# Other banks for the maxima, a cubic step in the root, one more expert and one product moved off VectorE, new orders

## What was changed

- The maxima of the scores (stage m) are computed in banks BM and BO, no longer in S0 and BM. The stacks use BM and the values BO.
- The reciprocal root of the norms takes one cubic step and one quadratic step, no longer three quadratic ones; VectorE's instructions of the root with its scaling are 9 in place of 11. A constant factor is left to gg.
- Experts 1, 3, 5 and 6 are weighted by ScalarE, where 2, 4 and 6 were; GpSimd adds one more result per group.
- The product of the keys with gq*gk is made by GpSimd, no longer by VectorE.
- The scale of the second attention goes into its projection; a small VectorE instruction on the maxima falls away.
- All lists of ORDER and UNREAD are new. UNREAD's counts sum to 140, where they summed to 183.

```diff
-SIDE = (2, 4, 6)
-UNREAD = {1: 4, 2: 3, 4: 4, 5: 3, 7: 4, ... 115: 3, 121: 4, 124: 4}
+SIDE = (1, 3, 5, 6)
+UNREAD = {1: 4, 2: 3, 4: 4, 5: 3, 8: 4, ... 108: 4, 115: 4, 116: 4}
...
+CUBIC = 0.375
...
     "pe": (
-        "wwwdnnnnmmaaaanannmmnaaamamaaaaamanmnanaaamnamaaaaaamamanmnmbnbaaambaamabaamaabmaaabnambaabambaanbmmnanaaadm",
-        "dmdmmbmbdmdmbaambaadmcdcmbdccacbacabccaabcaccaabnaccaccabaccaccaccamcacadccaccmdcdmcccmccbmcdcmbcdmcccabanca",
...
+        "wwwdnnnnmmamamaanaannmnmamaaaaamaaaaamaaanananmnaamamabaabmamaabaaambaanbanmnabmaaabnabababnmnanmdmadmambdab",
+        "daadbmaaabaadcbamccacabdcaadbcmacbaacbancacccbcacccmcccaccamcaccmccdacdbaadcbmccmncccbacmdcccbacadbaaccccamc",
...
# TensorE, stage m
-                take(S0, max_done, g, 2 * t + c + 1)
                 take(BM, max_done, g, 2 * t + c + 1)
-                for psum, part in ((S0, 2 * c), (BM, 2 * c + 1)):
+                take(BO, max_done, g, 2 * t + c + 1)
+                for psum, part in ((BM, 2 * c), (BO, 2 * c + 1)):
...
# GpSimd, stage n
+                elif name == "k_g":
+                    pool.wait_ge(kr_done.sem, kr_done.at(g))
+                    if g == 0:
+                        pool.wait_ge(head_done.sem, 1)
+                    k3 = kb[0:SC, 0:n, :].rearrange("p t (h d) -> p (t h) d", h=H)
+                    pool.tensor_tensor(k3, k3, gg_s[0:SC, :].unsqueeze(1).broadcast_to([SC, n * H, HD]), ALU.mult)\
+                        .then_inc(kf_done.sem, 1)
...
# GpSimd, stage c
-                    if i == 3:
-                        pool.wait_ge(sum_done.sem, sum_done.at(g, 1))
+                    if i >= 3:
+                        pool.wait_ge(sum_done.sem, sum_done.at(g, i - 2))
...
# VectorE, the root
-                if i == 1:
+                if i == 1 or i == 5:
                     return dve.tensor_tensor(root, v, y, ALU.mult)
-                if i % 2 == 0:
-                    return dve.scalar_tensor_tensor(out=r, in0=root, scalar=-0.5, in1=y, op0=ALU.mult, op1=ALU.mult)
-                if i < 7:
-                    dve.scalar_tensor_tensor(out=root, in0=r, scalar=1.5, in1=root, op0=ALU.add, op1=ALU.mult)
+                if i == 2:
+                    return dve.tensor_tensor(r, root, y, ALU.mult)
+                if i == 3:
+                    return dve.scalar_tensor_tensor(out=root, in0=r, scalar=-10.0 / 3.0, in1=r, op0=ALU.add, op1=ALU.mult)
+                if i == 4:
+                    return dve.scalar_tensor_tensor(out=y, in0=root, scalar=5.0, in1=y, op0=ALU.add, op1=ALU.mult)
+                if i == 6:
+                    return dve.scalar_tensor_tensor(out=r, in0=root, scalar=-0.5 * CUBIC ** 2, in1=y, op0=ALU.mult, op1=ALU.mult)
                 return dve.scalar_tensor_tensor(out=y, in0=r, scalar=1.5, in1=y, op0=ALU.add, op1=ALU.mult)
...
# VectorE, stage n
-                    cn.mark(dve.tensor_tensor(k3, k3, rk, ALU.mult))
-                elif name == "k_g":
-                    cn.meet()
-                    gg = gg_s[0:SC, :].unsqueeze(1).broadcast_to([SC, nh, HD])
-                    dve.tensor_tensor(k3, k3, gg, ALU.mult).then_inc(kf_done.sem, 1)
+                    dve.tensor_tensor(k3, k3, rk, ALU.mult).then_inc(kr_done.sem, 1)
...
# VectorE, stage m
-                                  pa[:, S0:BM + 1, 0:4 * SC].rearrange("p b (h k) -> p b h k", h=4), AX.X, ALU.max,
+                                  pa[:, BM:BO + 1, 0:4 * SC].rearrange("p b (h k) -> p b h k", h=4), AX.X, ALU.max,
...
# VectorE, stage d
-                    cd.mark(dve.tensor_reduce(nmax1[:, 0:n], pd[:, 0:n * SC].rearrange("p (t k) -> p t k", t=n), AX.X,
-                                              ALU.max, negate=True))
-                elif name == "nmax":
-                    cd.meet()
-                    dve.tensor_scalar(nmax1[:, 0:n], nmax1[:, 0:n], D ** -0.5, None, ALU.mult).then_inc(nmax1_done.sem, 1)
+                    dve.tensor_reduce(nmax1[:, 0:n], pd[:, 0:n * SC].rearrange("p (t k) -> p t k", t=n), AX.X,
+                                      ALU.max, negate=True).then_inc(nmax1_done.sem, 1)
```

More of the change, by code:

```diff
@@ L41 @@
 E, I = 8, 256
-SIDE = (2, 4, 6)
-UNREAD = {1: 4, 2: 3, 4: 4, 5: 3, 7: 4, 8: 4, 9: 4, 10: 4, 11: 4, 12: 4, 18: 4, 19: 4, 22: 3, 23: 4, 24: 4, 29: 3, 30: 4, 33: 2, 35: 3, 39: 4, 40: 4, 46: 4, 47: 3, 49: 3, 50: 4, 53: 2, 55: 4, 57: 3, 60: 4, 62: 2, 64: 4, 70: 3, 71: 4, 73: 2, 76: 2, 80: 4, 81: 4, 87: 2, 89: 3, 92: 3, 93: 3, 95: 4, 96: 4, 97: 3, 99: 4, 105: 4, 106: 4, 108: 1, 110: 2, 112: 4, 114: 2, 115: 3, 121: 4, 124: 4}
+SIDE = (1, 3, 5, 6)
+UNREAD = {1: 4, 2: 3, 4: 4, 5: 3, 8: 4, 9: 4, 10: 4, 11: 3, 13: 4, 15: 4, 25: 3, 27: 3, 28: 3, 30: 3, 32: 4, 34: 3, 36: 3, 38: 3, 40: 3, 48: 4, 49: 3, 51: 4, 53: 4, 57: 2, 60: 4, 62: 4, 66: 3, 67: 2, 72: 3, 77: 2, 81: 4, 86: 2, 88: 4, 90: 4, 91: 4, 94: 3, 98: 2, 100: 3, 102: 2, 108: 4, 115: 4, 116: 4}
 TAIL = 3
@@ L49 @@
 RSQRT_SEED = 1597463007.0
+CUBIC = 0.375
 WSCALE = 64.0
-LINKS_N, LINKS_B, LINKS_D = 13, 8, 7
+LINKS_N, LINKS_B, LINKS_D = 12, 8, 6
 S1, S0, BM, BO, PB = range(5)
@@ L68 @@
     "sp": (
-        "nnmnnmmnmnmmmnmnnannmmmmannnnbbbbmmdmmbnbbbannmmmndmbbnbabnnmmmncmdbbnbcnnbnammnmmndbcbbbanmmnmmdbcnbbnbnamm",
-        "ndmmnbnbbabmnmnndmmcnbbbbnamnmnmcmdbbbbmmnnmmncadcnbbbbmmnmamnndnnbbbbcmmmnamnndbbbbmnmcmnmandbnbnbcbmnmmnma",
-        "dcnbbbbadbbbbcdbdbbbcacc",
+        "nnnmmmnnamnnmmmmnmnmnnnmmbnbabbnnmmmanmdnbbbbnnmmmbmbbndabnmmndncnambbbmbdmncbnnnbbnbammcmmnbnbbabnmdmmdmnca",
+        "bnmnmbbbmnncambdbmnbnbmnmmndmncnbnambbbmmnmmdcbnbnnbbnmacabnmbnbnbmdnmncmnmbmdnmabnbbmcamnnmnbbnbbmdambcdmbb",
@@ L72 @@
+        "mbnncmdnmbbbbdcabbdbbccc",
     ),
     "pe": (
-        "wwwdnnnnmmaaaanannmmnaaamamaaaaamanmnanaaamnamaaaaaamamanmnmbnbaaambaamabaamaabmaaabnambaabambaanbmmnanaaadm",
-        "dmdmmbmbdmdmbaambaadmcdcmbdccacbacabccaabcaccaabnaccaccabaccaccaccamcacadccaccmdcdmcccmccbmcdcmbcdmcccabanca",
-        "annbccdmccccdbcacdccbaacbaacaccabccabnaccacccabaccacccaccmacccdaaccaccdmcdmcccmccbmcdccmbdmcccabancaannbcdmc",
-        "ccccbdcacdccbaacbaacacccbacabnaccacccabaccaccaccccamccaadccaccdmcdmcccmccbmccdmcbdmcccabancaannbccdmccccdbca",
@@ L78 @@
[L78 to L87, removed]
@@ L88 @@
-        "ccccccbccccccccccdccdccdccccdccdccccccccdccdccccccccccccccccccccccccccccccccccccccccccccccc",
+        "wwwdnnnnmmamamaanaannmnmamaaaaamaaaaamaaanananmnaamamabaabmamaabaaambaanbanmnabmaaabnabababnmnanmdmadmambdab",
+        "daadbmaaabaadcbamccacabdcaadbcmacbaacbancacccbcacccmcccaccamcaccmccdacdbaadcbmccmncccbacmdcccbacadbaaccccamc",
+        "bcaacbaadcmbmccbacmdccacabcnancacnaadcmdccamcdcmacdcaccaabcccdbcmaccaccbadaacbcaccaccbcadccbacdcbccncbmccbcc",
+        "acccamcabacacnannacdmcdccadmccamcdcmccbcmcbccacadcbaacdccabcacccccbadcaacdbcccacbcmacbacacbncmcccaccbmaccacc",
@@ new lines @@
+        "canaccannacdmcdccadcmcacmdcmccbcmccbcacadcbcaadccabcacccccbadcaacdbcccacbmccabaccabccmnccaccbamccacccanaccan",
+        "nacdmcdccadcmaccmdccmccbccmbcacadccbaadccabcacccccbadcaacdbcacccbmccabaccabcmncccaccbmaccacccanaccannacdmcdc",
+        "cadcmcacmdccmcbcmccbcacadccbaadccabcacccccbadcaaccdbccacbmcacbaccabcncmcccacbaccmacccanaccannacdmcdccadcmcam",
+        "cdccmcbccmcbcacadcaabcdcacbccaccccbadccaadbcacccbmaccbaccabcmcncccacbamccacccanaccannacdcmdccadcmcamcdccmcbc",
+        "mccbcacadcbacadccabccaccccbadcaacdbccaccbmaccbaccabccmncccacbamccacccanaccannacdmcdccadcmcamcdccmcbcccmbcaca",
@@ new lines @@
+        "dcabacdccabccaccccbadcaacdbcccacbcamcbaccabcmcnccaccbaccamcccanaccannacdmcdccadcmcamcdccmcbcmccbcacadcabacdc",
+        "acbccaccccbadcaacdbcccacbcmacbaccabcmcncccacbaccmacccanaccannacdmcdccadcmcamcdccmcbcmccbcacadcabadccacbcccac",
+        "ccbadcaacdbccaccbmaccbaccabcmcnccaccbaccmacccanaccannacdcmdccadcmcamcdccmcbcmccbcacadcbacadccabccaccccbadcac",
+        "adcbccacbmcacbaccabccmdccacbamcccaccacadaccadcmdcccaccdcamccmccbaabdcaaccabcmaccacdbaccccdcbcccccmcbcacdbcma",
+        "cbcmaccbacaaccacbacacaccaccadcdccdcccccdcccbdbccccccbccccccbccccccbccdcccbccdcbcccbcccbdccccccbccccccccccccc",
@@ L89 @@
+        "cccccdccccdccdcccccdcccdccccccccccdcccccdcccccccccccccccccccccccccccccccccccccccccccccccccc",
     ),
     "act": (
[L91 to L99, removed]
@@ L100 @@
-        "dabdccabacacabccabacncbnnaccaccacaccacccacdcdcbccdcbccbcdcbcbaccabacbaccabcdbabadacdbcacabcacbcabcacaccaccac",
-        "acaccbacadcbadbccbcdccbacbdccbacbabacabccaadcbdcabdccbcbccccccccccdccdcbccdcbccdbccbcbccccbcccbccbcdbccbcdcd",
-        "bccbccccbccbcccccccccccdcccdcccdccdccccccccdcccdcccccccccccccccccccccccccccccccc",
+        "wwwwdnnnnnnaaaanannnaaaaananaaaaanannnaabaabanbanabababababanbbannabaabnbannbnanndabdabdbadbababaabadbcbacba",
+        "ccabcaddbaabcacbncnnccacccccacaccacbcdacdbadbcccbncbacbcdcbacbabaccbccacabacabdcbacbdccacaccannnadcdcacdcabc",
@@ new lines @@
+        "acdcbccadbcacbnacbcanbabcabcccbacbadccbccdbncbccccbaccacaaannncdcdcacdccabcdcbcbccacbadbcacnbcabccabccnbadbc",
```

(56 more changed lines are left out.)

1 line of the change is left out of this document (added).

## The program it belongs to

```python
# x: (64, 128, 128), ctx: (64, 120, 128)
q = rms_norm((x @ Wq + bq).reshape(B, S, 16, 8), gq)       # first attention, x after a layernorm
k = rms_norm((ctx @ Wk + bk).reshape(B, Sc, 16, 8), gk)
out = softmax(q @ k.T / sqrt(8)) @ v
x = x + out @ Wproj + bproj
...
h = silu(conv1d(bit_linear(x, w1)))                         # feed-forward, x after a layernorm
x = x + bit_linear(h, w2)
...
bf = x @ w1_w.T + w1_b                                      # second attention, x after a layernorm
attn = softmax(bf @ ctx.T / sqrt(128))
x = x + concat(x_norm, attn @ ctx) @ w2_w.T + w2_b
...
affinity = softmax(x @ gate_w)                              # experts, x after a layernorm
out_e = (silu(x @ Wg[e]) * (x @ Wu[e])) @ Wd[e]             # e in 0..7
x = x + sum_e affinity[:, e] * out_e
```

## The kernel as it stood

| | before |
|---|---|
| time, median of 3 runs | 1197.34 us (1196.81 to 1197.93) |
| time of the profiled execution | 1196.35 us |
| its span | 1194.5 us |
| TensorE matmul busy | 1119.1 us (94%) |
| VectorE busy | 957.8 us (80%) |
| ScalarE busy | 833.9 us (70%) |
| GpSimd busy | 695.4 us (58%) |

### Its profile

How to read it: one execution, slowest core, us unless ns; L and a number is a source line. 1 busy time by engine, 2 the same in 40 slices (tenths; PEclk the granted TensorE clock), 3 DMA queues, 4 the chain that set the end, 5 groups by cost and what they waited for, 6 DMA issues and landing times.

```text
span 1194.5 us, 27343 instructions
## 1 busy us (share of the span) xinstructions
PE 1119.1 (94%) x10131; PEld 790.7 (66%) x10131; DVE 957.8 (80%) x2426; ACT 833.9 (70%) x1749; POOL 695.4 (58%) x893
## 2 busy tenths in 40 slices
...
GB/s 195 57 75 29 70 18 74 20 33 71 5 106 18 68 10 81 39 25 78 15 80 10 76 10 72 56 17 78 6 71 10 76 9 55 10 28 10 27 11 9
DMA packets 157299, 54.03 MB, mean 45 GB/s; under 512 B 130416, under 2 KB 156528, under 8 KB 156784
## 3 DMA queue, kind: packets, MB, share of 16 engines
...
## 4 chain that ended last, share of the span: by engine, by line
PE 70%; DVE 12%; ACT 8%; POOL 5%; issue 3%; DMA 1%; SPq 0%; POOLq 0%; DVEq 0%; ACTq 0%
PE py L756 16%; PE pg L746 4%; PE pu L746 4%; PE pu L748 3%; PE pu L747 3%; PE pg L748 3%; PE pg L747 3%; PE pa L605 3%; PE pb L652 3%; PE pa L595 2%; DVE q_st L1196 2%; PE pa L569 2%; ACT probs L831 2%; PE pa L612 2%; POOL xn L942 2%
## 5 line engine op out<-in xcount | busy, mean ns | idle before, releaser
L987 POOL TENSOR_TENSOR moe<-moe 128x512 f32<-128x512 f32 x256 | 326.6, 1283 | 215.8 <-ACT moe L917 108.7
L756 PEld LDWEIGHTS py<-wd_s,moe 128*128 128x128 f32 x1856 | 232.8, 191 | 38.0 <-issue 10.1
L756 PE MATMUL py<-wd_s,moe 128*128 128x128 f32 x1856 | 254.0, 280 | 3.3 <-ACT side L913 2.9
L1345 DVE SCALAR_TENSOR_TENSOR moe<-tg,pg 128x512 f32<-128x512 f32 x232 | 157.3, 678 | 49.8 <-ACT tg L901 48.0
L901 ACT ACTIVATE tg<-pg 128x512 f32<-128x512 f32 x232 | 139.5, 601 | 52.3 <-PE pg L748 50.1
L831 ACT ACTIVATE probs<-pa 120x512 f32<-120x512 f32 x256 | 139.0, 599 | 31.8 <-PE pa L595 31.6
L1196 DVE TENSOR_REDUCE q_st<-pa 128x8 f16<-128x960 f32 x128 | 147.9, 1156 | 15.0 <-PE pa L569 14.6
L917 ACT ACTIVATE moe<-pu 128x512 f32<-128x512 f32 x232 | 139.5, 601 | 9.6 <-PE pu L748 5.7
L746 PE MATMUL pg<-x4h,wg_h 128*128 128x512 f16 x232 | 88.9, 383 | 3.2 <-DVE moe L1345 1.6
L746 PE MATMUL pu<-x4h,wu_h 128*128 128x512 f16 x232 | 88.2, 380 | 0.0
L748 PE MATMUL pg<-x4h,wg_l 128*128 128x512 f16 x232 | 87.9, 379 | 0.0
...
## 6 DMA issues: line engine op xcount, KB each, us to landing
...
```

What stands on the lines that cost most here:

```text
L756: mm = pe.matmul(moe_y(g, e)[:, j, :], hu[:, u % 3, j * S:(j + 1) * S], wd_s[:, u, :], start=(half == 0 and j == 0), stop=(half == 1), ski ...
L987: pool.tensor_tensor(hu[:, u % 3, 0:wide], gw[:, u % 3, 0:wide], us[:, u % 3, 0:wide], ALU.mult)\
L1345: dve.scalar_tensor_tensor(out=gw[:, u % 3, 0:wide], in0=tg[:, u % 2, 0:wide], scalar=1.0, in1=moe_bank("g", g, u)[:, 0:wide], op0=ALU.add ...
```

## Timing with the edit

New time over old: 0.9834, so faster.

The kernel takes 1178.36 us (1176.68 to 1179.01) where the one before takes 1197.63 (1196.81 to 1200.11) beside it: 19.3 us less, a ratio of 0.9834 with a 95% interval of 0.9816 to 0.9851. The range foretold, 1182 to 1199 us, does not hold it.

What follows compares the result with a forecast made beforehand. TensorE was taken to bound the steady stretch, so only the ramp could gain: 5.9 us (dummies) and 5 us (VectorE) overlap to 6 us, and 1197.3 - 6 gives 1191.3 us, range 1182 to 1199 us.

Steps and rivals of the forecast that it cites:

- the ramp: Time before the first expert step: the place that can move, 6 us from fewer dummies and VectorE's lighter work together.
- the dummies: Unread matmuls in the ramp: 43 fewer, at 0.136 us each, take away 5.9 us of TensorE's time if in the way.
- the steady stretch: Where groups overlap, 400 to 600 us: TensorE sets the pace, its work does not change, and nothing was counted.
- The tail: End of the kernel: left as it is, no gain counted; TensorE idles 8.7 us in the last 95 us.
- The eight steps: TensorE's list: first expert step moves from its 130th step to its 122nd, taken as agreeing with the ramp's gain.
- The way to the other side: Low clock longer in the ramp, maxima waiting for the values' bank, half a microsecond more stall per group: about 1203 us; slower 0.17.
- the long stretch: First to last matmul of the experts' gate products; the prediction counted nothing for the steady stretch.
- VectorE's term: Chain of waits in the ramp, 54 to 195 us: VectorE's lighter work takes 5 us at most out of it.

## Review

### Why the prediction was wrong

**The main cause.** The time until group 0's first expert step, the ramp, is 13.5 us shorter (166.4 us in place of 179.9), and group 0's attention, from VectorE's first division by the softmax sums to the first residual, is 13.0 us shorter (25.7 us in place of 38.7). Half of that is the new order of the first steps together with the new banks of the maxima: set into the kernel before, with its work and its 183 dummies, they bring the attention to 32.2 us. The new places and number of the dummies (matmuls that nobody reads) take it to 28.4 us, and VectorE's lighter work takes it to 25.7 us. These steps of 6.5, 3.8 and 2.7 us are read from one trace of each kernel; the four traces with the order and the banks of before read 38.1 to 39.5 us for this attention. The order works only with the banks: the new head of the order with the old banks made the attention 45.1 us long and the kernel 1235.05 us, and with the maxima of two groups in the new banks it took 1209.48 us. And the place of the norms counts by itself: with 15 steps of group 2's norms put ahead of the end of group 0's attention again, 7.3 us of the 13.5 went, and the kernel took 1186.86 us in place of 1178.36.

**The lighter VectorE counts most behind the ramp.** With its root, product and scaling put back (at one set of places in the lists) the changed kernel takes 1207.04 us, 28.7 us more and 0.5% more than the one before. 4.6 us of that come in the ramp and 23.2 behind the first expert step, where TensorE then idles 38 us and not 21. In the old orders the lighter root and the missing scaling gave 0.46% and left the first expert step at 179.6 us (179.9). So the parts do not add up: new orders and banks without the lighter VectorE lose, part of the lighter VectorE without the new orders gives some 4 us, and all together give 19.3.

**Right: direction and place.** Faster was forecast, and TensorE's work as the bound of the steady stretch; TensorE is busy for 197.87 of 200 us there after, 197.22 before. The place named, the ramp, holds 13.5 of the 17.4 us by which the profiled span fell. The tail was taken to stay as it is, and it is 12.2 us both times.

**Wrong: the order was read and not priced.** The forecast was 6 us, from fewer dummies and VectorE's lighter work. That the first expert step moved from TensorE's 130th step to its 122nd was taken as agreeing with these 6 us, and the new order and the new banks got no term of their own. They were the largest term, 6.5 us of the attention on the old work. The eight steps do not show it: they are maxima, and seven of the eight stood behind group 0's first residual, where nothing was gained (from the split input of the feed-forward block to the first expert step it took 73.3 us before and takes 75.1 after). The gain lies ahead of that residual. There 20 norm steps of later groups stood on VectorE's list ahead of it and no longer do, besides one that GpSimd took over, and the residual came 14.3 us earlier, with 11.7 us less VectorE busy time ahead of it (50.68 us in place of 62.35). VectorE's list is not enough by itself: with 19 such steps moved behind in the kernel before and TensorE's list left alone, VectorE's busy time ahead of the residual fell to 53.25 us, the residual came only 0.5 us earlier, and the kernel took 1207.90 us.

**Wrong: the dummies.** They were priced at 0.136 us each, 5.9 us for 43. The row shows eight instructions in 1.09 us, but a dummy is two of them (183 dummies are 366 instructions in the trace), so it is 0.27 us, and TensorE's time in them fell by 10.8 us (57.37 to 46.61). Their number was not in the way all the same: with 43 fewer the kernel before became 0.33% slower, and with 43 more the changed kernel lost 5.5 us, none of it between group 0's first attention result and the first expert step. What helped was that they stand elsewhere, the 3.8 us above, and that was not in the forecast.

**The way to the other side.** It feared the low clock, waits for the values' bank and stalls of the new order, and 1203 us. From 100 to 200 us the changed kernel was indeed granted 0.91 of the full clock where the one before had 1.00. The way from the split input to the first expert step, most of which lies there, became 1.8 us longer. The waits of its maxima for VectorE to free the values' bank came to 1.0 us in the first 200 us. Both are small beside the gain, and the added stalls per group did not come: the long stretch became shorter.

**VectorE's term.** 5 us at most were to leave the chain of waits in the ramp. In the new orders it was 4.6 us, in the old ones 0.3 us (179.6 in place of 179.9 us, without the product and the expert). The size was right for the new orders alone.

**Missed: the long stretch.** Nothing was counted there; it became 3.9 us shorter. Which part did that was not told apart. The six edits that touched only the order, the banks or the dummies of the ramp each lengthened the rest of the span by 1 to 5 us, and on one chip seven executions of the kernel before lay between 1195.21 and 1201.12 us, so the 3.9 us are of the size of such differences.
